# Reordering the token-tile loads at the start of a fused attention and expert layer

## The edit

The load of tile 3 is issued when the second half of tile 2 has landed, tile 4's when the second half of head 0's weights has landed, and those of tiles 5 to 8 when the first half of head 1's has. Before, tiles 0 to 3 were issued at once, and tiles 4 to 8 after the first copy out of unit 0's projection. The load of tile 13 goes behind the turns of tiles 10 and 11, of unit 3's V and of unit 2's attention output, next to 14 and 15. The statistics of tile 4 move to step 3 of unit 1 and the other parts of tiles 4, 5 and 13 to 15 to other steps. VectorE normalises tile 2 before it takes the statistics of tile 3; ScalarE takes the root of tile 3 after the copy of tile 2's second half. TensorE does four more dummy matmuls before project_first.

```diff
-X_FIRST = {(1, 4): 4, (1, 8): 5, ..., (4, 6): 13, (5, 0): 14, (5, 2): 15}
+X_FIRST = {(1, 3): 4, (1, 8): 5, ..., (4, 7): 13, (5, 0): 14, (5, 4): 15}
-X_SECOND = {(1, 4): 4, ..., (4, 7): 13, (5, 0): 14, (5, 3): 15}
+X_SECOND = {(1, 3): 4, ..., (4, 8): 13, (5, 0): 14, (5, 4): 15}
-X_NORM = {(1, 6): 4, (1, 11): 5, ..., (4, 9): 13, (5, 2): 14, (5, 5): 15}
+X_NORM = {(1, 5): 4, (1, 10): 5, ..., (4, 11): 13, (5, 3): 14, (5, 7): 15}
-X_ROOT = {(1, 5): 4, (1, 10): 5, ..., (4, 8): 13, (5, 1): 14, (5, 4): 15}
+X_ROOT = {(1, 4): 4, (1, 9): 5, ..., (4, 10): 13, (5, 2): 14, (5, 6): 15}
-X_HALF = {(1, 6): 4, (1, 11): 5, ..., (4, 9): 13, (5, 2): 14, (5, 5): 15}
+X_HALF = {(1, 5): 4, (1, 10): 5, ..., (4, 11): 13, (5, 3): 14, (5, 7): 15}
...
-            for t in range(4):
+            for t in range(3):
                 load_x(t)
-            e.wait_ge(qkv_copied, 1)
-            for t in range(4, 9):
+            e.wait_ge(ld_x[1][2], 16)
+            load_x(3)
+            e.wait_ge(ld_w[1][0], 16)
+            load_x(4)
+            e.wait_ge(ld_w[0][1], 16)
+            for t in range(5, 9):
                 load_x(t)
...
             turn_att(1)
-            load_x(13)
             turn_tokens(10)
             turn_tokens(11)
             turn_v(3)
             turn_att(2)
-            load_x(14)
-            load_x(15)
+            for t in range(13, NT):
+                load_x(t)
...
-            for j in range(8):
-                e.matmul(bank(0, 256), sid, cbuf[:, 0:512].bitcast(BF16),
-                         start=True, stop=True)
+            def warm(n):
+                for j in range(n):
+                    e.matmul(bank(0, 256), sid, cbuf[:, 0:512].bitcast(BF16),
+                             start=True, stop=True)
+            warm(8)
             token_transposes(4)
             token_transposes(5)
+            warm(4)
             project_first()
...
-            for t in range(1, 4):
+            for t in range(1, 3):
                 x_first(t)
                 x_norm(t - 1)
                 x_second(t)
+            x_norm(2)
+            x_first(3)
+            x_second(3)
             x_norm(3)
...
                 copy_tokens(2 * t)
-                if t < 3:
+                if t < 2:
                     x_root(t + 1)
                 copy_tokens(2 * t + 1)
+                if t == 2:
+                    x_root(3)
                 if t < 3:
                     x_half(t + 1)
```

More of the change, by code:

```diff
@@ L76 @@
             (2, 3): (6, 0), (2, 4): (6, 1), (2, 6): (7, 0), (2, 7): (7, 1)}
[L79 to L89, removed]
+X_FIRST = {(1, 3): 4, (1, 8): 5, (2, 0): 6, (2, 1): 7, (2, 4): 8, (2, 6): 9,
+           (3, 0): 10, (3, 4): 11, (4, 0): 12, (4, 7): 13, (5, 0): 14, (5, 4): 15}
+X_SECOND = {(1, 3): 4, (1, 8): 5, (2, 0): 6, (2, 2): 7, (2, 5): 8, (2, 7): 9,
+            (3, 1): 10, (3, 5): 11, (4, 1): 12, (4, 8): 13, (5, 0): 14, (5, 4): 15}
+X_NORM = {(1, 5): 4, (1, 10): 5, (2, 2): 6, (2, 4): 7, (2, 7): 8, (2, 11): 9,
+          (3, 3): 10, (3, 7): 11, (4, 3): 12, (4, 11): 13, (5, 3): 14, (5, 7): 15}
+X_ROOT = {(1, 4): 4, (1, 9): 5, (2, 1): 6, (2, 4): 7, (2, 7): 8, (2, 9): 9,
+          (3, 2): 10, (3, 6): 11, (4, 2): 12, (4, 10): 13, (5, 2): 14, (5, 6): 15}
+X_HALF = {(1, 5): 4, (1, 10): 5, (2, 2): 6, (2, 5): 7, (2, 8): 8, (2, 11): 9,
+          (3, 3): 10, (3, 7): 11, (4, 3): 12, (4, 11): 13, (5, 3): 14, (5, 7): 15}
 def done_at(i, k):
```

## The program it belongs to

```python
x = x + _layernorm(attn(_layernorm(x)))      # x: (8, 2048, 2048) float32
x = x + _layernorm(ffn(_layernorm(x)))
# attn: causal, 16 heads of 128; qkv = x @ w_qkv (2048 x 6144), then out @ w_out (2048 x 2048)
# ffn:  x @ weight.T + 2.0 * (top-2 of 8 experts, LoRA rank 16, weights renormalised)
```

## The kernel as it stood

| | before |
|---|---|
| median of 3 runs | 1443.66 us |
| the profiled execution: its own time | 1443.64 us |
| its span on the slowest core | 1442.1 us |
| spans of the 8 cores | 1433.0 to 1442.1 us |
| TensorE matmul busy | 1398.6 us (97%) |
| VectorE busy | 568.2 us (39%) |
| ScalarE busy | 528.2 us (37%) |
| GpSimd busy | 160.7 us (11%) |
| TensorE busy in 0 to 10, 10 to 20, 20 to 30 us | 0.00, 3.81, 6.78 us |
| in 30 to 40, 40 to 50, 50 to 60 us | 9.72, 7.72, 8.99 us |
| in 60 to 75, 75 to 100, 100 to 130 us | 12.24, 21.33, 27.91 us |
| in 130 to 160, 160 to 200 us | 30.00, 40.00 us |

### Its profile

The page is one execution under the profiler, slowest core; times in us unless marked ns, Lnnn a source line. Parts: engine busy times, 40 slices in busy tenths (PEclk is TensorE's granted clock), DMA queues, the critical chain, the costliest instruction groups (busy, mean ns, idle before and its releaser), DMA issues.

```text
span 1442.1 us, 26350 instructions; the slowest of 8 cores (1433.0 to 1442.1 us)
## 1 busy us (share of the span) xinstructions
PE 1398.6 (97%) x8636; PEld 730.4 (51%) x8636; DVE 568.2 (39%) x1299; ACT 528.2 (37%) x901; POOL 160.7 (11%) x321
## 2 busy tenths in 40 slices
PE   4889999999999999999999999999999999999997
PEld 3655555555555555555555554554444444444443
DVE  4674232223232232322222332214353447566664
ACT  4545534434533534444345333452122122222222
POOL 1011111111101111111111022211000000000000
PEclk9999999999999999999999999999999999999999
DMA  9894714405414224144144148669931263343232
GB/s 198 230 213 77 105 16 67 63 19 67 53 30 59 43 44 63 20 62 63 20 67 59 23 59 109 108 114 174 204 91 62 88 103 89 88 102 118 88 102 89
DMA packets 188018, 124.37 MB, mean 86 GB/s; under 512 B 123376, under 2 KB 173168, under 8 KB 185968
## 3 DMA queue, kind: packets, MB, share of 16 engines
q1 hardware_dynamic: 135200, 79.66, 24.2%
q0 software_dynamic: 52688, 43.03, 21.5%
HBM read 119.67 MB, written 16.78 MB: 95 GB/s over the span
## 4 chain that ended last, share of the span: by engine, by line
PE 92%; DMA 3%; DVE 1%; issue 1%; SPq 1%; ACT 1%; DVEq 0%; POOL 0%; ACTq 0%; POOLq 0%
PE PS L577 42%; PE PS L726 15%; PE PS L834 15%; PE PS L712 8%; PE PS L689 8%; PE PS L584 2%; DMA R<-wqkv 1%; DMA R<-x 1%; DMA R<-R 1%; PE PS L845 1%; PE PS L857 1%; SPq L347 1%; DVE sst L898 0%; PE PS L634 0%; ACT R L1174 0%
## 5 line engine op out<-in xcount | busy, mean ns | idle before, releaser
L577 PE MATMUL PS<-R 128*128 128x512 bf16 x2880 | 719.1, 380 | 0.0
L1174 ACT ACTIVATE R<-PS,cbuf 128x512 bf16<-128x512 f32 (+3 forms) x640 | 384.1, 622 | 500.5 <-PE PS L689 490.8
L577 PEld LDWEIGHTS PS<-R 128*128 128x128 bf16 x2880 | 271.0, 98 | 271.5 <-issue 1.1
L834 PE MATMUL PS<-R 128*128 128x512 bf16 x1024 | 229.7, 379 | 0.0
L726 PE MATMUL PS<-R 128*128 128x512 bf16 x1024 | 223.4, 379 | 0.8 <-DVE R L941 0.7
L689 PE MATMUL PS<-R 128*128 128x512 bf16 (+3 forms) x640 | 202.0, 347 | 1.8 <-ACT R L1174 1.7
L489 POOL TENSOR_TENSOR R<-R,cbuf 128x128 bf16<-128x128 bf16 x256 | 108.5, 427 | 762.9 <-ACT R L1174 762.1
L712 PEld LDWEIGHTS PS<-R 128*128 128x128 bf16 x2176 | 142.1, 98 | 59.9 <-issue 7.5
L712 PE MATMUL PS<-R 128*128 128x129 bf16 x2176 | 165.3, 220 | 4.3 <-DMA R<-R 2.0
L726 PEld LDWEIGHTS PS<-R 128*128 128x128 bf16 x1024 | 99.8, 98 | 119.7 <-issue 1.4
L834 PEld LDWEIGHTS PS<-R 128*128 128x128 bf16 x1024 | 98.9, 98 | 115.0
(11 more groups left out here) (66 smaller groups left out, 565.1 us busy)
## 6 DMA issues: line engine op xcount, KB each, us to landing
R<-x SPq DMA_DIRECT2D x64, 512.0 KB, 7.0
R<-wqkv POOLq DMA_DIRECT2D x32, 768.0 KB, 13.6
out<-R SPq DMA_DIRECT2D x15, 1024.0 KB, 3.9
R<-w_out POOLq DMA_DIRECT2D x16, 512.0 KB, 12.2
R<-weightT POOLq DMA_DIRECT2D x8, 1024.0 KB, 39.8
R<-R SPq DMA_TRANSPOSE x151, 3.0
out<-R SPq DMA_DIRECT2D x4, 256.0 KB, 2.1
R<-ra POOLq DMA_DIRECT2D x1, 544.0 KB, 13.1
```

What stands on the lines that cost most here:

```text
L577: ins = e.matmul(to, wbf[:, w:w + 128], R1[:, x:x + 512], start=(c == 0), stop=(c == 15))
L834: e.matmul(to, x2T[t % 2][:, 128 * c:128 * c + 128], wT[:, 2048 * c + 512 * f:2048 * c + 512 * f + 512], start=(c == 0), stop=False)
L1174: e.activation(slot(x)[:, o:512], bank(score_bank(x))[:, o:512], AF.Exp, bias=EBIAS, scale=1.0).then_inc(exp_done)
```

## A guess before measuring

With TensorE gapless from 130 us, only earlier gaps could pay: 1 us at unit 0, 1.4 from tile 4's early load, 2.5 at unit 4, less 0.9 at unit 6, sum 4.0, giving 1439.7 us, range 1434.5 to 1445.

## On the chip

Change in run time: +0.30%.

The changed kernel takes 1448.58 us (median of 16 runs) beside 1443.88 us for the kernel before in the same comparison: the ratio is 1.0030, 95% interval 1.0019 to 1.0042, so about 4.3 us slower. (Both medians cover all executions; the ratio leaves out those that the chip's slower clock disturbed.)

What follows compares the result with a forecast made beforehand.

Steps and rivals of the forecast that it cites:

- The premise that TensorE has no gap from 130 us on: TensorE after 130 us: the change pays only through earlier gaps, and what it saves there should last to the end.
- 1 us at unit 0, from the weights and the clock: Unit 0's projection start: 1 us counted, of up to 1.6 for the clock and about 0.8 for head 0's weights.
- landed well ahead of these weights: Tile 3 before the change: it landed well ahead of head 0's weights, so holding it back frees little.
- about 4 us of slack before its turns: Tile 3 at the start: it has about 4 us of slack before its turns.
- up to 1.6: Unit 0's 24 matmuls: 5.42 us, against about 3.8 at the full clock; up to 1.6 us to gain.
- 2.37 us won by tile 4's early load: Copy of Q, held back by VectorE's 5.98 us wait for tile 4: TensorE's 2.37 us idle goes.
- 1 us for the DMA shared with head 1's second half: Tiles 4 to 7 share the DMA with head 1's second half: 1 us taken back, leaving 1.4.
- 2.5 us won at unit 4: Unit 4's 3.46 us DMA wait and 1.4 of slow matmuls: 2.5 of 4.9 us won with tile 13 moved.
- 0.9 lost at unit 6: Tiles 13 to 15 are ready later and unit 6 may wait: 0.9 us back.
- The way to no gain that it named: Head 1's second half some 4 us late, unit 6 waiting 3 us for tile 15: gains used up, 1446 us.

## Looking back

### Why the prediction was wrong

The main cause: two groups of loads were moved to where they collide with head 0's and head 1's weights on the same DMA engines, and each makes TensorE late by some 4 to 5 us at the start. (A unit is one head and one block of 512 tokens; unit 0 needs head 0's weights and tiles 0 to 3, unit 1 head 1's weights.) Holding tile 3's load until tile 2 had landed made tile 3 land at 31.2 us instead of 22.4 (means over the cores), and unit 0's projection ended 4.9 us late. Issuing tiles 4 to 8 as soon as parts of the weights had landed made the second half of head 1's weights land at 50.1 us instead of 40.9, and unit 1 waited for it: 3.1 to 8.7 us over the cores where tile 3 came on time. The two delays run side by side. With the held load alone undone the kernel stayed at 1449.17 us (ratio to the kernel before 1.0032), with the early loads of tiles 4 to 8 alone undone at 1447.43 (1.0036), and with both undone it took 1443.46 us beside 1443.42 of before (1.0000, 0.9990 to 1.0009).

Point by point. The forecast was 1439.7 us, a gain of 4.0; measured was a loss of about 4.3. The premise that TensorE has no gap from 130 us on, so that what happens at the start lasts, held only in the main: of 4.8 us lost by the ninth of the 64 units 3.7 were left at the last, and in the kernel before five cores wait 0.8 to 2.3 us near 875 us.

- It counted 1 us at unit 0, from the weights and the clock, and nothing against it, because tile 3 "landed well ahead of these weights" and had "about 4 us of slack before its turns". This is the step that failed: the sum has no term for tile 3's own later landing. The first clause looked at the tile's landing with its load issued ahead of the weights; held back, it is issued when 3 MB of them (as landed) are in flight and lands 8.8 us later, twice the slack. The gain itself was there: head 0's first half landed 2.2 us earlier on average (at 20.0 to 24.8 us on four cores, at 26.8 to 27.6 on the others, before at 25.4 to 27.8), and the 24 matmuls of unit 0's first half took 4.06 us on every core, before 5.4 on average (on the core whose rows were read 5.42, so the clock was worth 1.4 us there, not up to 1.6). TensorE then waited 3.3 to 6.5 us for tile 3, depending on the core, and the clock fell, so that on one core 72 matmuls took 8.86 us instead of 6.74. On balance unit 0 was 4.9 us late where 1 us of gain was forecast. The held load put alone into the kernel before cost it a ratio of 1.0024 (1.0013 to 1.0035).
- It counted 2.37 us won by tile 4's early load (TensorE's wait for a copy that VectorE had put behind tile 4's statistics), less 1 us for the DMA shared with head 1's second half. The mechanism was named, the size was wrong: these weights came 9.2 us later, not 1. Nor did the early issue bring tile 4 sooner: issued 5.6 us earlier, it landed 0.7 us earlier. The 2.37 us wait did go, since unit 0 itself was late and tile 4 had landed by then; but 2.37 us was the wait of one core, the largest of the eight, whose mean was 1.1 us.
- It counted 2.5 us won at unit 4 and 0.9 lost at unit 6, from the late loads and statistics of tiles 13 to 15. Unit 4's wait, 2.4 to 4.0 us over the cores, went (0.7 and 0.5 us were left on two), and on the core whose rows were read so did the slow matmuls after it (1.91 us instead of 3.08, so 1.2 us at half the clock, not 1.4): that part was too small. But unit 6 now waited 2.5 to 3.4 us for the DMA turns of the last tiles. These parts put alone into the kernel before shortened unit 2 to unit 4 by 4.1 us, lengthened unit 5 to unit 6 by 2.8 and unit 4 to unit 5 by 0.6, and left the time at 1443.70 us, ratio 0.9995 (0.9984 to 1.0007). The mechanism was right on both sides; of the net gain of 1.6 us the trace shows 0.7 from unit 2 to unit 6, and the time none that is clear of noise.
- The way to no gain that it named (head 1's second half some 4 us late, unit 6 waiting 3 us, 1446 us) had two of the three terms, but not tile 3's, and was given too little weight.

What stays open: how much each of the smaller parts (the dummy matmuls, tile 4's statistics one step earlier) is worth by itself. With the late loads of tiles 13 to 15 they come to nothing that can be measured: the kernel that kept all of these took the time of before, and TensorE's wait for the copy behind tile 4's statistics was still in it. The load of tile 4 and those of 5 to 8 were only put back together, so which of them delays head 1's weights is not shown; nor was the held load of tile 3 tried without the new order of VectorE and ScalarE.

### What to carry to other kernels

Where the DMA engines are busy, do not count on bandwidth for a load that is moved ahead: here the engines of one core moved 10.6 MB from 10 to 60 us before and 10.3 after, tile 4 landed 0.7 us earlier, and head 1's weights 9.2 us later. What it gains it takes from another load, and one has to name which one, and what waits for that one. A load that is held back meets what has been issued meanwhile: estimate its new landing from what is in flight at its new issue, not from its old landing. And a wait that is removed in a chain of loads may come up again one stage later; follow the chain to the stage behind which the engine is bound.

### What the runs showed of the hardware

Two queues with transfers in flight did not share the DMA engines evenly, and which one was favoured changed with time. With tile 3 issued at 17.79 us behind the weights, this is core 7 of the changed kernel from 18 to 23 us (queue, kind: packets, MB, share of 16 engines):

```profile
q0 software_dynamic: 744, 0.57, 99.9%
q1 hardware_dynamic: 14, 0.03, 1.7%
```

Tile 3 got 1.7% of the engines in its first 5 us (41.8% from 23 to 31 us, beside 67.4% for the weights); its transfers took 13.7 us from issue to landing. Over the cores it landed 14.1 us after tile 2, where before, issued ahead of the weights, it landed 4.7 us after it. From 42 to 52 us, with tiles 4 to 7 in flight, it was the other way round, 88.0% for the tiles and 11.3% for the weights, as shown above. The Trainium skill, page "DMA: Bandwidth & Descriptors", section "Issuing engines are not separate DMA queues", says that DMAs started by different engines run on the same 16 DMA engines and interleave. These rows agree, and show what it cost here: the weight load that ended last took 35.82 us from issue to landing on that core (34.3 us over the cores, before 25.2). By which rule a turn goes to one queue or the other no run here shows.

A pause of TensorE costs more than its length. After the 5.10 us wait for tile 3 on core 7, the first matmuls of 384 columns came every 0.32 us, half the pace of the later ones: the granted clock had fallen to the lower of its two levels (1.2 and 2.4 GHz). The 72 matmuls took 2.1 us longer than in the kernel before.
